# Column one-hots of 78 tiles: gathered by GpSimd from an identity matrix instead of compared by VectorE

**Profiler page.** The page is one execution under the profiler, slowest core; times in us unless marked ns, Lnnn a source line. Parts: engine busy times, 40 slices in busy tenths (PEclk is TensorE's granted clock), DMA queues, the critical chain, the costliest instruction groups (busy, mean ns, idle before and its releaser), DMA issues. The chain is left out here.

```text
span 2972.9 us, 38216 instructions
## 1 busy us (share of the span) xinstructions
PE 2479.2 (83%) x13580; PEld 1920.1 (65%) x13580; DVE 1727.7 (58%) x2697; ACT 1013.1 (34%) x1986; POOL 983.1 (33%) x905
## 2 busy tenths in 40 slices
PE   2565766349699797989998999999999998897989
PEld 1554555314366575767776777777777776686877
DVE  7997999899511896242223244444446776677221
ACT  0322555244444433212222243333334444423110
POOL 0786777220560772000000133333325555400000
PEclk7697888659899898999999999999999999999999
DMA  3003555353454232432122355555545666545023
GB/s 99 6 25 105 148 147 148 46 144 97 137 140 144 54 88 83 170 108 74 68 71 78 101 178 171 166 166 162 172 136 176 175 191 184 184 170 198 1 103 126
DMA packets 196162, 367.15 MB, mean 123 GB/s; under 512 B 32779, under 2 KB 93954, under 8 KB 195846
## 3 DMA queue, kind: packets, MB, share of 16 engines
q1 hardware_dynamic: 146096, 223.42, 22.5%
q0 software_dynamic: 48800, 138.83, 17.3%
q10 hardware_dynamic: 1078, 2.47, 0.4%
HBM read 266.96 MB, written 96.14 MB: 122 GB/s over the span
## 5 line engine op out<-in xcount | busy, mean ns | idle before, releaser
L1622 POOL DMA_INDIRECT r_got<-t_y,r_meta x392 | 384.5, 981 | 1053.2 <-DMA t_y<-r_y 591.8
L1919 PE MATMUL bank<-r_w_hi,r_hT_hi 128*128 128x512 f32 x1600 | 636.9, 398 | 20.7 <-DVE r_w_lo L1714 16.5
L1921 PE MATMUL bank<-r_w_hi,r_hT_lo 128*128 128x512 f32 x1600 | 626.1, 391 | 0.0
L1920 PE MATMUL bank<-r_w_lo,r_hT_hi 128*128 128x512 f32 x1600 | 625.8, 391 | 0.0
L1771 DVE SCALAR_TENSOR_TENSOR r_got<-r_got,r_weigh,r_g_hi 128x512 fp32r<-128x512 f32 x392 | 273.0, 748 | 193.3 <-ACT r_g_hi L1662 192.2
L1919 PEld LDWEIGHTS bank<-r_w_hi,r_hT_hi 128*128 128x128 f32 x1600 | 301.9, 189 | 97.8 <-DVE r_w_lo L1714 19.2
L1921 PEld LDWEIGHTS bank<-r_w_hi,r_hT_lo 128*128 128x128 f32 x1600 | 301.6, 189 | 64.8
L1920 PEld LDWEIGHTS bank<-r_w_lo,r_hT_hi 128*128 128x128 f32 x1600 | 302.3, 189 | 59.4
L1662 ACT ACTIVATE r_g_hi<-r_got,r_weigh 128x512 fp32r<-128x512 f32 x392 | 258.5, 716 | 176.2 <-PE bank L1889 123.3
L1283 POOL DMA_INDIRECT t_list<-rec,cell x160 | 215.7, 1348 | 285.2 <-issue 191.0
L763 POOL DMA_INDIRECT m_gl<-t_xl,lsrc x208 | 229.3, 1103 | 79.0 <-issue 63.1
(11 more groups left out here) (372 smaller groups left out, 4501.4 us busy)
## 6 DMA issues: line engine op xcount, KB each, us to landing
t_y<-r_y SPq DMA_DIRECT2D x160, 256.0 KB, 2.1
r_stage<-in_L_gnn_weight_dram SPq DMA_DIRECT2D x128, 256.0 KB
t_tiles<-u_pairs SPq DMA_DIRECT2D x52, 320.0 KB, 2.5
a_c_in<-t_tiles SPq DMA_DIRECT2D x128, 130.0 KB
m_xrq<-t_xr SPq DMA_DIRECT2D x208, 64.0 KB
t_x<-x SPq DMA_DIRECT2D x20, 512.0 KB, 5.8
t_counts<-a_c_out SPq DMA_DIRECT2D x64, 100.0 KB
q_p<-t_counts SPq DMA_DIRECT2D x10, 640.0 KB, 4.7
```

Source lines behind the costliest of these rows:

```text
L1622: pool.indirect_dma_start(out=got[:, slot, :].bitcast(F32), out_offset=None, in_=t[f"y{f}"][:, :], in_offset=bass.IndirectOffsetOnAxis(ap= ...
L1919: nc.tensor.matmul(ps[s % 4][:, :], hT_hi[:, k, rows], w_hi[:, k, :], start=(k == 0), stop=False)
L1920: nc.tensor.matmul(ps[s % 4][:, :], hT_hi[:, k, rows], w_lo[:, k, :], start=False, stop=False)
L1921: last = nc.tensor.matmul(ps[s % 4][:, :], hT_lo[:, k, rows], w_hi[:, k, :], start=False, stop=(k == KD - 1))
```

**Old kernel.**

| | us |
|---|---|
| median of 3 runs | 2985.07 |
| profiled execution | 2974.96 |
| its span | 2972.9 |
| TensorE busy | 2479.2 (83%) |
| VectorE busy | 1727.7 (58%) |
| ScalarE busy | 1013.1 (34%) |
| GpSimd busy | 983.1 (33%) |

**Reference program.**

```
h = maximum(layernorm(x), 0)
# layer 0: attention over edges (src -> dst) plus self loops, 4 heads of 64
p     = exp(e - segment_max(e, dst)[dst])
alpha = p / (segment_sum(p, dst)[dst] + 1e-16)
out   = segment_sum(alpha * xl[src], dst)          # [1250, 256]
x     = x + out @ W_up                             # W_up [256, 1024]
...
# layer 1: sums over the same edges, grouped by src
rowsum  = segment_sum(e, src);  h_prime = segment_sum(e * h[dst], src)
```

**Change tried.** VectorE makes two of four column one-hots in even steps and three in odd steps; GpSimd fetches the others (78 of 208) row by row from a 384 x 320 fp16 identity matrix in device memory, with an indirect DMA for each tile, by the integer column indices `col_i`. The identity matrix is made by VectorE and stored by SyncE in the softmax stage. The rings of the one-hots hold 4 steps instead of 3. GpSimd's 28 transfers into `tab` are issued three to a step, behind the gathers of that step.

```diff
 # softmax_phase
+            sp.wait_ge(s_eye, 3)
+            sp.dma_start(t["eye"].rearrange("(k p) c -> p k c", p=P), eye[:, :, :]).then_inc(s_eye_out, 16)
+            sp.wait_ge(s_eye_out, 16)
...
             nc.vector.tensor_tensor(u[:, :], run[:, 1:LS + 1], u[:, :], ALU.subtract).then_inc(s_d, 1)
+            dve.wait_ge(s_eye_row, 1)
+            link(nc.vector.tensor_copy(eye_at[:, :], eye_row[:, :]))
+            for k in range(3):
+                nc.vector.tensor_scalar(eye[:, k, :], cst["along16"][:, 0:CW], eye_at[:, k:k + 1], None, ALU.is_equal).then_inc(s_eye, 1)
             dve.wait_ge(s_f, 1)
 # up_phase
-        NR = 3
+        NR, NO = 3, 4
...
+        def own(m):
+            return 2 if m % 2 == 0 else 3
+        def fetched(m):
+            return sum(4 - own(q) for q in range(m % NO, m + 1, NO))
...
         def _(pool):
             nc.gpsimd.iota(row_i[:, :], pattern=[[1, 1]], base=0, channel_multiplier=1).then_inc(s_iota, 1)
-            for s in range(MINE, NS):
-                n = nc.gpsimd.value_load(last[0:1, s:s + 1], min_val=0, max_val=LS - 1)
-                pool.dma_start(tab[:, s, :], hist[:, bass.ds(n, 1), :].rearrange("p n d -> p (n d)")).then_inc(s_tab_g, 16)
+            pool.wait_ge(s_col, 1)
+            for m in range(LQ):
+                if m >= NO:
+                    pool.wait_ge(s_cmm, 4 * (m - NO + 1))
+                for x in range(own(m), 4):
+                    pool.indirect_dma_start(out=one_c[:, m % NO, x, :], out_offset=None, in_=t["eye"][:, :],
+                                            in_offset=bass.IndirectOffsetOnAxis(ap=col_i[:, 4 * m + x:4 * m + x + 1], axis=0)).then_inc(s_got[m % NO], 16)
+                for s in range(MINE + 3 * m, min(MINE + 3 * m + 3, NS)):
+                    n = nc.gpsimd.value_load(last[0:1, s:s + 1], min_val=0, max_val=LS - 1)
+                    pool.dma_start(tab[:, s, :], hist[:, bass.ds(n, 1), :].rearrange("p n d -> p (n d)")).then_inc(s_tab_g, 16)
...
             def one_hots(m):
-                if m >= NR:
-                    dve.wait_ge(s_cmm, 4 * (m - NR + 1))
+                if m >= NO:
+                    dve.wait_ge(s_cmm, 4 * (m - NO + 1))
...
-                nc.vector.tensor_tensor(one_c[:, m % NR, :, :], along16[:, 0:CW].unsqueeze(1).to_broadcast([P, 4, CW]),
-                                        col16[:, cut].unsqueeze(2).to_broadcast([P, 4, CW]), ALU.is_equal).then_inc(s_one, 1)
+                k = own(m)
+                nc.vector.tensor_tensor(one_c[:, m % NO, 0:k, :], along16[:, 0:CW].unsqueeze(1).to_broadcast([P, k, CW]),
+                                        col16[:, 4 * m:4 * m + k].unsqueeze(2).to_broadcast([P, k, CW]), ALU.is_equal).then_inc(s_one, 1)
...
+            nc.vector.tensor_copy(col_i[:, :], col16[:, :]).then_inc(s_col, 1)
             for m in range(LQ):
                 one_hots(m)
...
                 pe.wait_ge(s_one, m + 1)
                 for x in range(4):
+                    if x == own(m):
+                        pe.wait_ge(s_got[m % NO], 16 * fetched(m))
                     if m >= 1:
                         pe.wait_ge(s_cout, 4 * (m - 1) + x + 1)
```

More of the change, by code:

```diff
@@ L735, in softmax_phase @@
         u, f = sb("u", [P, LS]), sb("f", [P, LS])
+        eye, eye_row, eye_at = sb("eye", [P, 3, CW], F16), sb("eye_row", [P, 3], I32), sb("eye_at", [P, 3])
         pm, pt = sb("pm", [P, 2, 4 * P]), sb("pt", [P, 2, 4 * P])
@@ L743, in softmax_phase @@
         s_d, s_f, s_scan = sem("rescale_logs"), sem("rescales"), sem("joined")
-        s_chain = sem("v_chain")
+        s_chain, s_eye_row, s_eye, s_eye_out = sem("v_chain"), sem("eye_rows"), sem("eye_made"), sem("eye_out")
         rep, zb, vb, pb, eb = ps[0], (ps[1], ps[2]), (ps[3], ps[4]), ps[5], (ps[6], ps[7])
@@ L755, in _ @@
                     sp.dma_start(xrq[i * SB:(i + 1) * SB, n % NX, :].bitcast(F32), t["xr"][bass.ds(s * SB, SB), :]).then_inc(s_xr[n % NX], 16)
+            sp.wait_ge(s_eye, 3)
+            sp.dma_start(t["eye"].rearrange("(k p) c -> p k c", p=P), eye[:, :, :]).then_inc(s_eye_out, 16)
+            sp.wait_ge(s_eye_out, 16)
         @block.gpsimd
         def _(pool):
+            nc.gpsimd.iota(eye_row[:, :], pattern=[[P, 3]], base=0, channel_multiplier=1).then_inc(s_eye_row, 1)
             for n in range(LQ):
@@ L932, in up_phase @@
         col16, row16 = sb("col16", [P, LS], F16), sb("row16", [P, LS], F16)
-        one_r, one_c = sb("one_r", [P, NR, 4, P], F16), sb("one_c", [P, NR, 4, CW], F16)
+        one_r, one_c = sb("one_r", [P, NO, 4, P], F16), sb("one_c", [P, NO, 4, CW], F16)
         pairs = sb("pairs", [P, NR, 4, CW], F16)
+        col_i = sb("col_i", [P, LS], I32)
         lastf, row_i, rowf, upto = sb("lastf", [P, NS]), sb("row_i", [P, 1], I32), sb("rowf", [P, 2]), sb("upto", [P, 2, NS])
@@ L939, in up_phase @@
         s_out = [sem(f"pairs_out{r}") for r in range(NR)]
-        s_chain, s_iota = sem("v_chain"), sem("iota")
+        s_chain, s_iota, s_col = sem("v_chain"), sem("iota"), sem("columns_ready")
+        s_got = [sem(f"one_hots_in{r}") for r in range(NO)]
         block = ctx.enter_context(nc.Block())
@@ L997, in one_hots @@
             def one_hots(m):
-                if m >= NR:
-                    dve.wait_ge(s_cmm, 4 * (m - NR + 1))
+                if m >= NO:
+                    dve.wait_ge(s_cmm, 4 * (m - NO + 1))
                 cut = slice(4 * m, 4 * m + 4)
-                nc.vector.tensor_tensor(one_r[:, m % NR, :, :], along16[:, 0:P].unsqueeze(1).to_broadcast([P, 4, P]),
+                nc.vector.tensor_tensor(one_r[:, m % NO, :, :], along16[:, 0:P].unsqueeze(1).to_broadcast([P, 4, P]),
                                         row16[:, cut].unsqueeze(2).to_broadcast([P, 4, P]), ALU.is_equal)
-                nc.vector.tensor_tensor(one_c[:, m % NR, :, :], along16[:, 0:CW].unsqueeze(1).to_broadcast([P, 4, CW]),
-                                        col16[:, cut].unsqueeze(2).to_broadcast([P, 4, CW]), ALU.is_equal).then_inc(s_one, 1)
+                k = own(m)
+                nc.vector.tensor_tensor(one_c[:, m % NO, 0:k, :], along16[:, 0:CW].unsqueeze(1).to_broadcast([P, k, CW]),
+                                        col16[:, 4 * m:4 * m + k].unsqueeze(2).to_broadcast([P, k, CW]), ALU.is_equal).then_inc(s_one, 1)
             def up_add(b):
@@ L1078, in _ @@
                 for x in range(4):
+                    if x == own(m):
+                        pe.wait_ge(s_got[m % NO], 16 * fetched(m))
                     if m >= 1:
                         pe.wait_ge(s_cout, 4 * (m - 1) + x + 1)
-                    nc.tensor.matmul(ps[4 + x][:, 0:CW], one_r[:, m % NR, x, :], one_c[:, m % NR, x, :], start=True, stop=True).then_inc(s_cmm, 1)
+                    nc.tensor.matmul(ps[4 + x][:, 0:CW], one_r[:, m % NO, x, :], one_c[:, m % NO, x, :], start=True, stop=True).then_inc(s_cmm, 1)
                 k = step_at(m)
@@ L2270, in gnn_kernel @@
          "list": nc.dram_tensor("t_list", [LT * P, REC], I32, kind="Internal").ap(),
+         "eye": nc.dram_tensor("t_eye", [3 * P, CW], F16, kind="Internal").ap(),
          "y0": nc.dram_tensor("t_y0", [NP * R, HALF], F32, kind="Internal").ap(),
```

**Outcome.** The kernel now needs 0.56% more time.

The changed kernel takes 3000.73 us (median of 7 runs, 2996.82 to 3008.72), the kernel before 2984.93 us beside it: the ratio is 1.0056, 95% interval 1.0043 to 1.0068. That is 15.8 us or 0.56% slower. The profiled execution of the changed kernel took 3002.56 us, its span is 3000.8 us. It lies 27.9 us above the span of the kernel before (2972.9 us): 2.1 us of that arise ahead of the projection stage, 19.5 us in it and 6.3 us behind it, where the change touches nothing. What stands behind the stage varied from 2201.4 to 2209.2 us between the eight profiled executions of this document, so of single profiles only the stage itself is read.

What follows compares the result with a forecast made beforehand. VectorE was taken to bound the projection stage. Queue delay +20, later start +1.5, identity matrix +1, savings -4.5 and -8 gave about +10 us: 2995 us forecast, range 2980 to 3008.

Steps and rivals of the forecast that it cites:

- What bounds the stage: Projection stage: VectorE bounds it, busy 29.03 of 34 us from 606 to 640 us and 38.59 of 40 from 640 to 680.
- What VectorE saves, 0.33 us a tile and 26 us in all: Column one-hots of the projection stage: 1.04 ns an element, 0.33 us a tile of 320, 26 us for 78 tiles.
- The delay by GpSimd's queue, about 20 us and 1.5 us for the later start: Steps 0 to 9: 15 gathers at 1.2 us, 18 us, plus 1.5 us later start; normalization about 20 us later.
- What releases the normalization: Ahead of all projections: VectorE waits for the last of GpSimd's 28 transfers into u_tab, 4.8 us at step 13 before the change.
- About 12.5 us won back behind the normalization (4.5 and 8): VectorE's saving: about 4.5 us from steps 14 to 22, about 8 rather than 15 us from the last 30 steps.
- The sum: Whole kernel: +20 +1.5 +1 - 4.5 - 8 = about +10 us; slower by over 0.2% had chance 0.60.
- The identity matrix, under 1 us: Softmax stage: the identity matrix adds under 1 us, entered in the sum as +1.

**Why the direction came out, the size by luck, and two steps did not.**

The main cause: the gathers of the first 13 steps slow the steps themselves, so that the normalization, and with it all ten projections, comes 16.0 us later (52.9 us after the stage's first VectorE instruction instead of 36.9 us). GpSimd works off a step's gathers and then three transfers into `tab`, one behind the other. Until the normalization, from 602 to 655 us, its queue hardly waits for anyone (busy us, mean ns, idle before and what ended it), while TensorE waits for the gathered one-hots (total us, times, longest):

```profile
L989 POOL DMA_INDIRECT u_one_c<-t_eye,u_col_i x22 | 24.6, 1117 | 9.6 <-issue 4.9 <-DVE u_col_i L1048 3.2 <-PE bank L1111 1.5
L993 POOL DMA_DIRECT2D u_tab<-hist x28 | 15.5, 564 | 3.4 <-issue 3.3
```

```profile
PE bank L1111 <- DMA u_one_c<-t_eye,u_col_i: 31.0, 10, 8.8
```

With the pauses that the profile puts down to nobody ("issue") that is 24.6 + 4.9 + 15.5 + 3.3 = 48.3 of 53 us in GpSimd's queue. VectorE runs into the end of its ring of 4 steps and waits 21.3 us. Against that it has 6.1 us less to do there (25.65 instead of 31.73 us busy), and 0.8 us more wait for the last transfer: 21.3 - 6.1 + 0.8 = 16.0 us. With gathers in these steps alone the kernel was slower (ratio 1.0044 to the kernel before), with gathers everywhere else it was not (0.9991), nor with everything else kept and no gather (1.0005). In that last kernel the normalization came 3.3 us later, by the later start of GpSimd's transfers, so the gathers make 12.7 of the 16.0 us. That their time in the queue sets the pace, rather than the time until their data lands, is read from these rows; no run parted the two.

- **What bounds the stage.** The prediction named VectorE. In the kernel before that holds for the steps ahead of the normalization and no longer for the projections, where TensorE (36.77 of 40 us busy) and VectorE (36.94) stood side by side.
- **What VectorE saves, 0.33 us a tile and 26 us in all.** Right: 77.1 us became 51.3 us.
- **The delay by GpSimd's queue, about 20 us and 1.5 us for the later start.** Right that GpSimd's queue delays the normalization, but too large, 16.0 us, and by another path. A gather took a little more than the 1.2 us forecast, (24.6 + 4.9) / 22 = 1.34 us with its pause, but the transfers between gathers went faster than one in 1.2 us: three of them took 1.7 to 1.8 us together at several steps. GpSimd's last was issued 42.6 us after the stage's first instruction, only 8.3 us later than before. The rest of the delay is the wait of the steps for their gathered one-hots, which the sum did not have. The sum also counted the later start twice: 18 us of gathers and 1.5 us are the "about 20", and 1.5 us were added again.
- **What releases the normalization.** Wrong: the prediction had GpSimd's last transfer. It was SyncE's twelfth, issued at 653.0 us, which stands behind the store of step 10 and so behind its gathers. With SyncE's transfers issued ahead of its loop (2995.86 us, ratio 1.0031) the normalization waited for no transfer, but ScalarE's copy of W_up, behind the counts of step 12, took over: VectorE waited 5.83 us for it, and `wu_lo`, the low part of W_up that it computes from the copy, came no sooner. The delay is that of the steps, not that of the transfers into `tab`.
- **About 12.5 us won back behind the normalization (4.5 and 8).** This is the step that failed: nothing came back (from the normalization to the end of the stage 134.2 us before, 137.6 us after). The prediction read TensorE's 36.77 of 40 us as a cap that leaves half of the saving; it leaves none. A block of the projections with the counts of three steps costs TensorE 10 us as it is (8.7 us with those of two). The trace of before shows the turns of successive blocks:

```profile
701.71 1.09 PE L1060 MATMUL bank<-ident,u_tab 128*64 128x128 f32 x16
...
711.71 1.09 PE L1060 MATMUL bank<-ident,u_tab 128*64 128x128 f32 x16
...
721.71 1.10 PE L1060 MATMUL bank<-ident,u_tab 128*64 128x128 f32 x16
```

The trace of the changed kernel has the same distance, 10.1 us, and in front of each `u_comb` ScalarE waits 5.5 us for TensorE, as before, and VectorE for ScalarE:

```profile
693.69 1.09 PE L1088 MATMUL bank<-ident,u_tab 128*64 128x128 f32 x16
...
700.17 0.60 ACT L1013 ACTIVATE u_comb<-bank 128x512 fp32r<-128x512 f32 x1 [5.46 <-PE bank L1101]
...
700.80 0.69 DVE L1075 TENSOR_TENSOR u_comb<-bank,u_comb 64x512 fp32r<-64x512 f32 x1 [1.64 <-ACT u_comb L1013]
...
703.78 1.09 PE L1088 MATMUL bank<-ident,u_tab 128*64 128x128 f32 x16
```

Of a block TensorE spends 1.0 us on the turn, 5.3 us on 16 matmuls with W_up, and 3.7 us on the counts of three steps, beside which the copies of ScalarE take 4.06 us for 12. VectorE's saving ends as a wait for `u_comb`, 22.8 us where it was 5.3 us. With gathers from step 13 on alone the kernel was no faster than before (ratio 0.9991, interval 0.9975 to 1.0007). With half of the W_up matmuls left out of both, the same 58 gathers were worth 14 us by the runs and 7.9 us of the stage in the profiled executions: the gain was there, and TensorE hid it.

One stretch was not TensorE's. Right behind the normalization two gathers of the changed kernel took 4.2 and 5.3 us in GpSimd's queue, where the median is 0.96 us:

```profile
661.13 4.22 POOL L989 DMA_INDIRECT u_one_c<-t_eye,u_col_i  x1 [0.30 <-issue]
667.44 5.26 POOL L989 DMA_INDIRECT u_one_c<-t_eye,u_col_i  x1 [2.09 <-PE bank L1111]
```

With gathers from step 13 on alone they took 4.63 and 7.05 us. There TensorE waited 4.71 us for the data of the second, VectorE 5.76 us for the first block, and from the normalization to the first subtraction of a turned block that kernel took 21.25 us, where the kernel before took 18.15 us. So in this stretch it was GpSimd's queue that ate what VectorE saves. With half of the W_up matmuls left out the same two gathers took 4.62 and 7.05 us and cost the same 3.1 us, which is part of why less than 19 us came out.

- **The sum.** About +10 us was forecast and +15.8 us measured. A delay taken 5.5 us too long (21.5 against 16.0) and a gain of 12.5 us that never came have partly made up for each other. That the time lay in the range is luck: two errors of opposite sign.
- **The identity matrix, under 1 us.** Right: three comparisons of 300 ns, while VectorE's wait for ScalarE behind them shrank from 5.57 to 4.72 us. The stage starts 2.1 us later in the changed kernel's profile, but VectorE was as much later ahead of the comparisons (562.51 against 560.39 us). Without gathers, with matrix and ring kept, the kernel took 2987.90 us beside 2986.61 us, with an interval of the ratio (0.9995 to 1.0015) that holds 1.

**What to carry to other kernels.**

Before work is moved off the busiest engine of a stage, ask in each part of the stage which engine comes next and how far below it stands: here TensorE was busy 36.77 and VectorE 36.94 of the same 40 us, and 19 us of saved work were worth nothing until TensorE was relieved. Work that goes to an idle queue also takes its place in order there; a queue on whose work a later step hangs is not free because it shows idle time. When a wait ends on a transfer, look for what the transfer itself waited for: to move it ahead only showed the next wait behind the same pace.

**What the runs showed of the hardware that was not expected.**

A gather of 128 rows of 640 bytes takes GpSimd 0.96 us in the median, but its data landed 2.5 to 7.6 us after the issue:

```profile
L989 POOL DMA_INDIRECT u_one_c<-t_eye,u_col_i x78: 940/958/5258, 605.8 to 777.7; - x78
...
DMA to landing us min/median/max: 2.5/3.5/7.6
```

The Trainium skill, page "Perfetto Trace Analysis", section "DMA Instruction — SWDGE (GPSIMD)", says that the profile's end of such an instruction is the end of descriptor generation and not that of the movement; this trace agrees, 0.96 us against 3.5 us. The page "DMA: Bandwidth & Descriptors" of the Trainium skill, section "Anatomy of one DMA — SWDGE (gpsimd) path", fits a DMA of GpSimd's queue with 2.0 us plus bytes / 436e3, which for 81,920 bytes is an estimate of 2.2 us. The trace's shortest is 2.5 us and its median 3.5 us, here beside stores of 320 KB a step, so the measurement is the one to use.

The long gathers ended with VectorE's work. In the four profiled kernels that gather right behind the normalization, two gathers each took 4.2 to 7.05 us. The first of each pair ended 0.81 to 0.82 us after VectorE's 4.4 us subtraction for `wu_lo`, the second 0.82 to 0.83 us after VectorE's last one-hot ahead of a pause (672.70 against 671.87 us in the changed kernel). In the changed kernel's first steps gathers beside one-hots of the same kind took 2.0 us at most. What holds the long ones was not tried.

In the changed kernel the granted clock of TensorE was 0.92 from 715 to 737 us, and the turn at 732.65 us took 1.79 instead of 1.09 us; the kernel with late gathers alone had 0.93 from 716 to 739 us, the kernel before and the one without gathers 1.00 there. Gathers do not always bring it: the kernel with SyncE's transfers ahead has all of them and had 1.00 from 715 to 737 us. Such a value is a mean over the two levels, 1.2 and 2.4 GHz: the turn and the first W_up matmuls ran slower, those after 736.5 us again 0.33 us apart. TensorE had waited 0.52 us for ScalarE before the counts ahead of it, as in the blocks around it. That block took 11.5 us instead of 10. What brings it about was not tried.
